# Two stages of a fused transformer kernel find their small constants, first context tiles and first weights already in place

### Which function is being tuned?

```python
x = x + attention(layernorm(x), ctx)        # 16 heads of 128, q and k rms-normed, Wo 2048 -> 512
x = x + ffn0(layernorm(x))                  # Hadamard-rotated gated FFN, inner 2048
x = x + ssm(ctx, z=layernorm(x))            # state-space layer over 512 channels, 16 states
x = x + experts(layernorm(x))               # 16 experts, top 2, and a shared one

def ffn0(x):
    x = fwht(x * SU_ug) / 64
    up, gate = x @ W_up.T * (Ws[:2048] * 64), x @ W_gate.T * (Ws[2048:] * 64)
    x = fwht(silu(gate) * up * SU_dp) / 64
    return x @ W_down.T * (Wscale_dp * 64)

def ssm(h, z):                              # per channel e, state n, time t
    u = silu(causal_conv4(in_proj @ h) + conv_b)
    dt, Bm, Cm = split(x_proj @ u)
    delta = softplus(dt_proj @ dt + dt_bias)
    state[t] = state[t-1] * exp(delta[t] * A) + delta[t] * u[t] * Bm[t]
    return (sum_n state * Cm + D * u) * silu(z)
```

### Which lines change?

A new object, Bridge, holds tiles that live through attention, preparation and mixing: the identity, the Hadamard block, nine small constants, the two context tiles (which are also the first two gate/up weight tiles of mixing) and a raw tile. Attention loads the ten strided constants, in its pairs 1 to 7, the input projection, and the context of batches 0 and 1 for preparation; preparation loads the first two gate/up weights. Preparation no longer normalizes first: the input projection, the first input products and W_down go first, the reciprocal root is taken by one power on GpSimd instead of 14 small VectorE steps, and the normalization of the four row tiles is spread over the first four steps of the main loop.

```diff
 # attention, sync queue
-                    if i + 2 < PAIRS * B:
-                        sp.wait_ge(s_v, 2 * i + 2)
...
-                        load_ctx(i + 2)
+                    sp.wait_ge(s_v, 2 * i + 2)
...
+                    load_ctx(i + 2)
+                    if b == B - 1 and 1 <= hp:
+                        for to, src in strided[hp - 1::PAIRS - 1]:
+                            sp.dma_start(to, src, allow_slow_non_contiguous=True).then_inc(s_strided, 16)
+                    if b == 1 and hp == PAIRS - 1:
+                        sp.wait_ge(s_w, 2 * PAIRS)
+                        sp.dma_start(raw[:, 0:ET * CD].rearrange("p (t d) -> p t d", t=ET),
+                                     in_proj.rearrange("(t p) d -> p t d", p=P)).then_inc(s_inproj, 16)
 # the bridge
+        self.gu = [m.sb(f"gu{i}", [P, 2, 2, KD, P], F32R) for i in range(2)]
+        self.raw = m.sb("raw", [P, 4 * DIM])
+    def ctx(self, i):
+        return self.gu[i][:, :, :, :, :].rearrange("p a b k n -> p (a b k n)").rearrange("p (h k s) -> p h k s", h=2, k=KC)
 # preparation, sync queue
+                def load_gu(i):
+                    sp.wait_ge(s_x, ET * (B - 1 + i))
+                    sp.dma_start(bridge.gu[i][:, :, :, :, :].bitcast(F32), guT[i]).then_inc(s_gu, 16)
...
-                sp.dma_start(in_raw, in_proj.rearrange("(t p) d -> p t d", p=P)).then_inc(s_iin, 16)
-                sp.dma_start(ident_sb[:, :], ident).then_inc(s_ident, 16)
-                sp.dma_start(had_f[:, :], had).then_inc(s_hin, 16)
...
                 load_down(0)
                 sp.dma_start(x_raw[:, :], x_proj).then_inc(s_in, 16)
                 sp.dma_start(dt_raw[:, :, :], dt_proj.rearrange("(t p) r -> p t r", p=P)).then_inc(s_in, 16)
-                load_ctx(0)
...
                 load_down(1)
-                load_ctx(1)
                 load_down(2)
...
                 store_u(2)
+                load_gu(0)
...
                 store_u(3)
+                load_gu(1)
 # preparation, TensorE
-                pe.wait_ge(s_ident, 16)
-                pe.wait_ge(s_iin, 16)
                 turn_input(0)
-                turn(0)
                 turn_input(1)
-                turn(1)
-                turn(2)
+                turn_rank()
                 turn_down(0)
-                turn_rank()
-                turn(3)
                 turn_dt()
...
                     if s + 3 < DN:
                         turn_down(s + 3)
+                    if s < TB:
+                        turn(s)
 # preparation, ScalarE: norm(s) before u(s), norm_out(s) after down_hi(s + 3), for s < 4
 # preparation, GpSimd
+                pool.tensor_tensor(rstd[:, :], var_eps[:, :], power[:, :], ALU.pow).then_inc(s_root, 1)
 # preparation, VectorE
-                spread()
-                dve.wait_ge(s_hin, 16)
-                dve.tensor_copy(had_r[:, :], had_f[:, :]).then_inc(s_had, 1)
-                signed_hadamard()
...
-                input_lo(0)
-                scale_down(0)
-                input_lo(1)
-                down_lo(0)
-                down_lo(1)
+                dve.tensor_copy(had_r[:, :], had_f[:, :]).then_inc(s_had, 1)
+                dve.tensor_scalar(dsc[:, :], dscale[:, :], INTER ** -0.5, None, ALU.mult).then_inc(s_dsc, 1)
+                input_lo(0)
+                input_lo(1)
+                dve.wait_ge(s_dsc, 1)
+                scale_down(0)
+                spread()
+                down_lo(0)
+                shifts()
+                down_lo(1)
+                signed_hadamard()
 # mixing, sync queue
                 load_delta(0)
                 load_du(0)
                 load_rows(0)
-                load_gu(0)
                 for i in range(1, ET):
                     load_delta(i)
                     load_du(i)
-                load_gu(1)
                 load_rows(1)
                 load_gu(2)
```

More of the change, by code:

```diff
@@ L101, in split_product, with stage_attention @@
     return pe.matmul(out, ll, rh, start=False, stop=stop)
[L104 to L119, removed]
+def stage_attention(nc, xs, x, ctx, xT, ctxT, Wq, Wk, Wv, Wo, gq, gk, W_gate, W_up, guT, Wg, Wu, Wd, split_w, ident, in_proj, bridge, strided):
     D = P
@@ L134, in stage_attention @@
     with Scope(nc, "att") as m:
-        ident_sb = m.sb("ident", [P, P])
+        ident_sb, raw = bridge.ident, bridge.raw
         ones = m.sb("ones", [P, 1])
@@ L143, in stage_attention @@
         xn = m.sb("xn", [P, 2, KD, S], F32R)
-        cxs = [m.sb(f"cx{i}", [P, 2, KC, S], F32R) for i in range(2)]
+        cxs = [bridge.ctx(i) for i in range(2)]
         kn = m.sb("kn", [P, TB, HP, D])
@@ L187, in stage_attention @@
         s_nst, s_cst = [m.sem(f"norm_stored{b}") for b in range(B)], [m.sem(f"ctx_stored{b}") for b in range(B)]
+        s_strided, s_inproj = m.sem("strided_in"), m.sem("in_proj_in")
         s_gain, s_ones, s_whi = m.sem("gain"), m.sem("ones_set"), m.sem("first_w_hi")
@@ L331, in _ @@
                 sp.wait_ge(s_est, 16 * PAIRS * B)
+                sp.wait_ge(s_strided, 16 * len(strided))
+                sp.wait_ge(s_inproj, 16)
+                for i in range(2):
+                    sp.wait_ge(s_cx[i], 16 * PAIRS * B // 2)
                 sp.wait_ge(s_fst, 16 * (PAIRS * B + 1))
@@ L949, in hadamard_sign @@
     return -1 if bin(i & j).count("1") % 2 else 1
-class Scales:
+class Bridge:
     def __init__(self, m, steps):
         self.ident = m.sb("ident", [P, P])
+        self.had = m.sb("had", [P, P])
         self.wsc = m.sb("wscale", [P, 2 * steps])
@@ L960, in __init__ @@
         self.skip = m.sb("skip", [P, ET])
+        self.su = m.sb("su", [P, KD])
+        self.dscale = m.sb("dscale", [P, KD])
+        self.taps = m.sb("taps", [P, ET, TAPS])
+        self.conv_b = m.sb("conv_b", [P, ET])
+        self.dt_b = m.sb("dt_b", [P, ET])
+        self.gu = [m.sb(f"gu{i}", [P, 2, 2, KD, P], F32R) for i in range(2)]
+        self.raw = m.sb("raw", [P, 4 * DIM])
+    def ctx(self, i):
+        return self.gu[i][:, :, :, :, :].rearrange("p a b k n -> p (a b k n)").rearrange("p (h k s) -> p h k s", h=2, k=KC)
 STATES = 16
@@ L965, with stage_prep @@
 ET = DIM // P
-def stage_prep(nc, xs, uT0, hs, wdT, W_down, Wscale_dp, SU, ctxT, in_proj, conv_w, conv_b, x_proj, dt_proj, dt_bias,
-               u_d, delta_d, du_d, bc_d, ident, had, scales, Wscale_ug, SU_dp, A_log, skip):
+TAPS = 4
+def stage_prep(nc, xs, uT0, hs, wdT, W_down, ctxT, x_proj, dt_proj, u_d, delta_d, du_d, bc_d, guT, bridge):
     INTER = W_down.shape[1]
@@ L977, in stage_prep @@
     NX = RANK + 2 * STATES
-    TAPS = conv_w.shape[1]
     SC = DIM ** -0.5
@@ L981, in stage_prep @@
     with Scope(nc, "prep") as m:
-        ident_sb = scales.ident
-        had_f = m.sb("had_f", [P, P])
+        ident_sb, had_f, su, dscale = bridge.ident, bridge.had, bridge.su, bridge.dscale
+        taps, cb, db, half = bridge.taps, bridge.conv_b, bridge.dt_b, bridge.raw
         had_r = m.sb("had", [P, P], F32R)
-        su = m.sb("su", [P, KD])
-        dscale = m.sb("dscale", [P, KD])
         dsc = m.sb("dsc", [P, KD])
@@ L989, in stage_prep @@
         dT = m.sb("dT", [P, 2, 2, DIM], F32R)
-        half = m.sb("half", [P, INTER])
         x_raw = m.sb("x_raw", [NX, DIM])
@@ L995, in stage_prep @@
         dtT = m.sb("dtT", [RANK, DIM])
[L996 to L999, removed]
+        cx = [bridge.ctx(i) for i in range(2)]
         conv = [m.sb(f"conv{i}", [P, S]) for i in range(CONVS)]
@@ L1009, in stage_prep @@
         var_eps = m.sb("var_eps", [P, TB])
-        guess = m.sb("guess", [P, TB])
-        newton = m.sb("newton", [P, TB])
+        power = m.sb("power", [P, TB])
         rstd = m.sb("rstd", [P, TB])
         shift = m.sb("shift", [P, TB])
-        in_raw = relu[0][:, :, 0:CD]
+        in_raw = bridge.raw[:, 0:ET * CD].rearrange("p (t d) -> p t d", t=ET)
         normed = [relu[1][:, i, :] for i in range(2)]
@@ L1020, in stage_prep @@
         ps_t, ps_r, ps_n = m.ps("down_turned", [P, DIM]), m.ps("down_rotated", [P, DIM]), m.ps("first_turned", [P, DIM])
-        s_dsin, s_ident, s_hin, s_su, s_in, s_iin = (m.sem(f"{n}_in") for n in ("dscale", "ident", "had", "su", "weights", "in_proj"))
-        s_scales = m.sem("scales_in")
+        s_in, s_gu = m.sem("weights_in"), m.sem("gate_up_in")
+        s_power, s_var, s_root = m.sem("power_done"), m.sem("var_done"), m.sem("root_done")
         s_had, s_hs, s_dsc = m.sem("had_rounded"), m.sem("had_signed"), m.sem("dscale_done")
@@ L1124, in _ @@
                 sp.wait_ge(s_wst, 16 * KD)
-                sp.wait_ge(s_scales, 16 * 4)
+                sp.wait_ge(s_gu, 16 * 2)
             @block.tensor
@@ L1173, in turn_rank @@
                 def turn_rank():
-                    pe.wait_ge(s_in, 16 * 5)
+                    pe.wait_ge(s_in, 16 * 2)
                     pe.wait_ge(s_tl, KC)
@@ L1187, in channels @@
                     b, t = divmod(n, ET)
-                    if t == 0:
-                        pe.wait_ge(s_cx[b % 2], 16 * (b // 2 + 1))
```

(57 more changed lines are left out.)

34 lines of the change are left out of this document (5 added, 29 removed).

### What does the profiler show before the change?

How to read it: one execution, slowest core, us unless ns; L and a number is a source line. 1 busy time by engine, 2 the same in 40 slices (tenths; PEclk the granted TensorE clock), 3 DMA queues, 4 the chain that set the end, 5 groups by cost and what they waited for, 6 DMA issues and landing times. The chain is left out here.

```text
span 2477.7 us, 31987 instructions
## 1 busy us (share of the span) xinstructions
PE 2260.7 (91%) x10784; PEld 1745.7 (70%) x10784; DVE 1768.8 (71%) x3390; ACT 1291.6 (52%) x2246; POOL 1366.2 (55%) x1107
## 2 busy tenths in 40 slices
PE   5899999999999999999695899899899986999994
PEld 4788888888888888888551666566566554777773
DVE  7676776777677676766585898898898996634344
ACT  3555555554555555555475766766766653223331
POOL 2444444444444444444185887997998993233331
PEclk9999999999999999999897999999999997899997
DMA  7655555464645545452446766565565532369865
GB/s 298 239 192 197 183 183 200 154 217 170 218 161 194 193 172 206 158 204 107 161 139 232 250 190 208 166 209 180 174 206 176 188 107 89 120 225 347 335 216 194
DMA packets 148066, 480.77 MB, mean 194 GB/s; under 512 B 24577, under 2 KB 61697, under 8 KB 124481
## 3 DMA queue, kind: packets, MB, share of 16 engines
q1 hardware_dynamic: 138208, 449.78, 51.7%
q0 software_dynamic: 7520, 24.74, 2.8%
q10 hardware_dynamic: 2176, 4.19, 0.4%
HBM read 361.19 MB, written 117.47 MB: 193 GB/s over the span
## 5 line engine op out<-in xcount | busy, mean ns | idle before, releaser
L671 POOL TENSOR_SCALAR att_probs<-att_probs,att_recip 128x512 f32<-128x512 f32 x256 | 179.2, 703 | 377.3 <-DVE att_recip L765 377.3
L1918 POOL TENSOR_TENSOR mix_drive<-mix_du,mix_rows 128x512 f32<-128x512 f32 x256 | 326.5, 1282 | 36.8 <-DMA mix_rows<-bc_d 9.4
L1989 DVE TENSOR_TENSOR_SCAN mix_state<-mix_state,mix_drive 128x512 f32<-128x512 f32 x256 | 312.9, 1222 | 42.4 <-POOL mix_drive L1918 30.1
L563 ACT ACTIVATE att_probs<-att_s,att_bias,att_rq 128x512 f32<-128x512 f32 x256 | 199.9, 781 | 226.9 <-DVE att_bias L761 226.6
L1772 ACT ACTIVATE mix_state<-mix_delta,mix_a 128x512 f32<-128x512 f32 x256 | 175.9, 690 | 217.8 <-DVE mix_drive L2000 188.0
L1903 POOL TENSOR_TENSOR mix_y<-mix_y,mix_drive 128x512 f32<-128x512 f32 x180 | 230.7, 1282 | 46.5 <-DVE mix_drive L2000 46.3
L1682 PE MATMUL mix_down<-mix_wd,mix_hT 128*128 128x512 f32 x512 | 233.9, 600 | 7.7 <-DVE residual_x L2020 7.7
L569 ACT CAST att_pT<-att_pt 128x512 fp32r<-128x512 f32 x256 | 143.6, 591 | 174.1 <-PE att_pt L385 169.5
L760 DVE TENSOR_REDUCE att_nmax<-att_s 128x1 f32<-128x512 f32 x256 | 174.8, 683 | 62.8 <-PE att_s L101 62.7
L801 DVE TENSOR_TENSOR att_pT<-att_pt,att_pT 128x512 fp32r<-128x512 f32 x256 | 170.1, 685 | 65.0 <-ACT att_pT L569 58.3
L1682 PEld LDWEIGHTS mix_down<-mix_wd,mix_hT 128*128 128x128 f32 x512 | 98.1, 192 | 110.1 <-issue 96.1
(11 more groups left out here) (384 smaller groups left out, 6670.8 us busy)
## 6 DMA issues: line engine op xcount, KB each, us to landing
mix_gu<-guT SPq DMA_DIRECT2D x64, 1024.0 KB, 8.3
att_xn<-normT SPq DMA_DIRECT2D x31, 2048.0 KB, 8.6
split_w<-att_expert_w SPq DMA_DIRECT2D x32, 1536.0 KB, 6.4
lead_w<-split_w SPq DMA_DIRECT2D x16, 3072.0 KB, 12.1
mix_rows<-bc_d SPq DMA_DIRECT2D x128, 256.0 KB, 5.0
att_cx<-ctxT SPq DMA_DIRECT2D x30, 1024.0 KB, 8.6
guT<-att_ffnT SPq DMA_DIRECT2D x32, 512.0 KB, 6.1
mix_wd<-wdT SPq DMA_DIRECT2D x16, 1024.0 KB, 7.9
```

Source lines behind the costliest of these rows:

```text
L563: act.activation(probs[:, n, :], ps_s[n % 2][:, :], ACT.Exp, bias=bias[:, n:n + 1], scale=rq[:, n:n + 1], accum_out=sums[:, n:n + 1]).then ...
L671: pool.tensor_scalar(probs[:, n, :], probs[:, n, :], recip[:, n:n + 1], 1.0, ALU.mult, ALU.mult).then_inc(s_pn, 1)
L1918: pool.tensor_tensor(drive[q % RING][:, :], du[i % DUS][:, :], rows[g % ROWS][:, 0, :], ALU.mult).then_inc(s_drive, 1)
L1989: dve.tensor_tensor_scan(h[:, :], h[:, :], drive[q % RING][:, :], 0.0, ALU.mult, ALU.add).then_inc(s_scan, 1)
```

### How fast was the old version?

| what | value |
|---|---|
| time, median of 3 runs | 2483.26 us (2483.11 to 2485.51) |
| profiled execution | 2479.53 us, span 2477.7 us |
| busy over the span | TensorE 91%, VectorE 71%, GpSimd 55%, ScalarE 52% |
| last addition of attention (VectorE) starts | 1211.15 us, takes 0.69 us |
| preparation: first instruction | 1213.12 us |
| preparation: last work | 1346.0 us (1345.31 + 0.69) |
| mixing: first instruction | 1351.18 us |
| mean DMA busy share, 100 to 1200 us | 49.7% for the main queue |
| load of one 1024 KB piece of W_down, issue to landing | 5.4 us median |

### What happened to the run time?

Change in run time: -0.31%.

The changed kernel takes 2476.67 us in the median (2471.92 to 2480.55 over 13 runs), the kernel before 2483.26 us (2479.57 to 2489.57 over 13 runs). The ratio is 0.9969 with a 95% interval of 0.9959 to 0.9979: 7.7 us less, between 5.2 and 10.2 (the two medians by themselves differ by 6.6 us). That is faster by 0.31%, in the range of the prediction and about 3 us short of the 10.8 us that it named.

What follows compares the result with a forecast made beforehand. Bulk work stays unchanged; time moves only at two barriers where engines idle for loads and a serial start. 2483.3 - 6.7 (preparation) - 4.5 (mixing) + 0.7 (delayed prefetches) = 2472.8, named as 2472.5 us; range 2465 to 2479.

Steps and rivals of the forecast that it cites:

- the two places: Barriers at the start of preparation and of mixing, where engines idle for loads and a serial start; only there time moves.
- The first convolution 6.7 us sooner: Start of preparation: with early loads and the new order, the first convolution starts near 1228.4 instead of 1235.11, 6.7 us earlier.
- the input product: Preparation, before the signed Hadamard blocks: comes at about 1225, after the low half of W_down at 1223.5.
- the first piece of W_down: Preparation: lands near 1218.5 and is scaled by 1219.8, before statistics of some 3 us.
- That the loop keeps this gain: Preparation's main loop: the 6.7 us gained at the first convolution enters the sum in full.
- the four moved normalizations: Preparation's loop steps, bounded by VectorE: ScalarE has room for the four normalizations, so nothing is counted.
- Mixing's start 4.5 us sooner: Start of mixing: gate weights off the queue bring the third scan, at 1370.8 before, about 4.5 us earlier.
- the second delta would come 2.6 us sooner: Start of mixing: taking the gate weights off the queue brings later deltas 2.6 us forward.
- the silu would no longer be late: Start of mixing, ScalarE: the gate product's silu, which held ScalarE before the third scan, is freed.
- TensorE's start, 17 us earlier: Mixing: TensorE's head start is worth no more, as VectorE and TensorE are nearly full (93.85 and 98.19 of 100 us).
- The 0.7 us charged for the strided loads in attention: Attention, DMA half busy: strided loads running beside it delay prefetches, costing 0.7 us.
- The strongest way to a slower kernel: Attention: strided loads delay activation loads in seven iterations by 2.5 us each, 17.5 us against 11.2, giving 2489.6; slower 0.05.

### Why was the prediction right, and where it was off?

**The direction and the two places were right.** The change makes the kernel 7.7 us faster (ratio 0.9969, 0.9959 to 0.9979) because two stages start sooner. First, preparation: from the last addition of attention to the first convolution it took 23.96 us before and 17.24 after. Second, mixing: from its first instruction to the last product for the down projection it took 681.74 us before and 677.64 after. From the last addition of attention to the end of mixing the two profiles differ by 8.5 us. With either half of the change to preparation taken out the whole gain in time was gone (ratios 1.0004 and 0.9996).

**The first convolution 6.7 us sooner: right, to a tenth.** The forecast followed the new program order with the durations of the old trace and put it 17.25 us (1228.4 - 1211.15) after the last addition. Its steps hold too: counted so, the input product was due after 13.9 us and came after 14.06. One step had some luck. It let the first piece of W_down land 5.4 us after its issue; that figure is the median of the loads and stores of that tile in the kernel before, and its four loads alone had 6.8. In the changed kernel VectorE began to work on that piece 5.4 us after its issue (1212.38 to 1217.74), as nothing large stood before it in the queue.

The runs added what the forecast did not say: neither half of the change, as built here, does this alone. With the early loads and the old order of work the convolution started after 23.91 us, since four normalizations stood in front of it in every engine's program. With the new order and the loads back in preparation it started after 22.22 us, since TensorE waited 5.55 us for the input projection and 5.01 us for a 2 KB vector, which stood behind a 1024 KB tile and which a shared semaphore made it wait for. With a semaphore of its own for what TensorE uses, the new order might give more than these 1.7 us; that was not run. Nor was the root taken on GpSimd parted from the order: by VectorE's rows it is up to 1.6 of the 6.7 us. Both kernels ran as long as the kernel before (ratios 1.0004 and 0.9996, intervals across 1), although both had their gate weights early. The gain comes from the two together: a start that leaves the waits out of the program order, and data that are there for it. The Trainium skill, page "DMA: Bandwidth & Descriptors", section "Rules for kernel authors", advises to issue a load early and to wait on its semaphore late; this case agrees for the input projection, but the 23.91 us show that early data were worth nothing here while the order waited for something else.

**That the loop keeps this gain: this term was too large.** The prediction carried 6.7 us unchanged to the end of preparation. From the last addition to mixing's first instruction the changed kernel took 135.64 us and the kernel before 140.03: 4.4 us were left. The largest single loss, 1.4 us, is at the ninth convolution: it starts 5.01 us behind the eighth, where before it was 3.61. The windows of the changed kernel on either side show why (PE, PEld, DVE, ACT and POOL busy, then PEclk, the granted TensorE clock as a share of 2.4 GHz):

```profile
core 0: us, PE busy (x) PEld busy (x) DVE busy (x) ACT busy (x) POOL busy (x), PEclk, DMA share, GB/s
1255.60:1258.60 3.00, 2.46 (x9) 1.01 (x8) 2.89 (x5) 2.36 (x5) 2.86 (x2) 1.00 0.00 0
1258.60:1261.60 3.00, 3.00 (x8) 2.22 (x9) 2.90 (x5) 1.57 (x3) 3.00 (x2) 0.57 0.92 271
```

TensorE's granted clock falls from 1.00 to 0.57, that is to 1.2 GHz for most of the second window, and the 128x512 product takes 0.63 us instead of 0.39; VectorE then waits 1.31 us for what TensorE and ScalarE hand it. In the kernel with the constants loaded four times, which has the same preparation, the same stretch ran at full clock:

```profile
1259.40:1262.40 3.00, 3.00 (x14) 1.92 (x12) 2.89 (x5) 2.45 (x5) 3.00 (x2) 1.00 0.98 289
```

In the window before it TensorE was as busy there as in the changed kernel (2.47 against 2.46 of 3 us). There the gap was 3.61 us again, as it was in the kernel with two extra loads in mixing, whose preparation is the same too. With four times the constants preparation took 134.03 us, 6.0 less than before: of the 6.6 us that it had won at the first convolution (17.36 against 23.96) it kept nearly all, and from the first convolution to the last it took 76.85 us against 76.79 before. So the 1.4 us are not work that the change adds to the loop, and the four moved normalizations cost nothing that these profiles show; the loss goes with where the clock falls, which differs between executions. A second loss is in the profile of every kernel but the one before: from the last convolution to mixing's first instruction they take 39.7 us or more, and both profiles of the kernel before 39.28. Its cause, worth about 0.5 us, is open.

**Mixing's start 4.5 us sooner: right in mechanism, too low at the third scan and near the mark at the end.** The forecast said that the second delta would come 2.6 us sooner, without 1024 KB ahead of it, and that the silu would no longer be late. The delta came 3.4 us sooner and the silu lost its wait of 2.08 us; the third scan came 5.4 us sooner, 4.5 of it were left at VectorE's second product for the down projection, which waited 1.03 us for TensorE, and 4.1 at the end of mixing. That the end comes so near the 4.5 is in part luck: the forecast was 0.9 us low at the scan and took none of the loss behind it. With the gate weights loaded late again, the third scan was back at 19.86 us and mixing at 682.14. With them in place and two idle 1024 KB loads at the old places in the queue the third scan came after 17.24 us, so some 3 us belong to the queue and a little over 2 to the weights. TensorE's start, 17 us earlier (12.1 counted from mixing's first instruction), was indeed worth no more: it stood 6.04 us for VectorE's first product.

**The 0.7 us charged for the strided loads in attention: not found.** With the constants loaded about four times over, attention's last addition started at 1211.08 us, and with none at 1211.63; in the kernel before it did at 1211.15 and at 1209.43. Counted from a store issued just before the first of these loads would go out, the last addition came after 892.58 us in the changed kernel, 892.60 with four times the loads, and 892.70 and 892.67 in the kernel before. The strongest way to a slower kernel, 2.5 us for each of seven iterations, is refuted with it: four times the loads should have cost over 40 us, and that kernel ran at 0.9937 of the one before it. The Trainium skill, page "DMA: Bandwidth & Descriptors", section "Rules for kernel authors", says that a strided or non-contiguous last dimension lowers to one descriptor per element; the trace agrees in kind, 28000 more packets under 512 B for three more copies, and shows that beside attention, with its queue 49.7% busy, they cost nothing that can be seen.

**The sum.** The terms, 6.7 and 4.5 gained and 0.7 lost, make 2472.8 us; the prediction named 2472.5, 10.8 less than before, with no reason for the last 0.3. The run gave 2476.67, or 7.7 less by the ratio. In the profiled pair the two gains are 4.4 and 4.1 us in place of 6.7 and 4.5, so 2.3 us of the difference are seen in preparation behind its first convolution and 0.4 in mixing. The rest is within what the interval (5.2 to 10.2 us) leaves open, and stages that the change does not touch move as much: the expert stage took 253.7 and 256.9 us in two profiles of the unchanged kernel, and 258.1 in that of the changed one. Whether any of that follows from the change stays open.

### What carries over to other kernels?

Plan early loads and the order of the work together: ask of each engine's program what it waits for last at the start of a stage, and move the load and the work that stands in front of it; here each alone, as built, was worth at most 1.7 us and both 6.7. Look also at what a semaphore counts: one that an engine needs for two loads and that counts five held it 5.01 us. A prefetch also pays by what it takes out of the queue: of 5.4 us at the start of mixing some 3 came from loads of 256 KB that no longer stood behind one of 1024 KB. Expect less than the whole gain at the head of a stage to reach its end when the loop behind it sometimes runs TensorE at half clock: 4.4 of 6.7 us in one profile, 6.0 of 6.6 in another.

### What did the runs show of the hardware?

A small load can be the late one when it stands behind a large one: in the kernel with the late loads a 2 KB vector, issued 1.6 us after a 1024 KB tile on the same queue, ended a wait of 5.01 us. In the changed kernel the strided loads take about as long as the context tile issued ahead of them, or longer. Issues of attention, with KB each and us to landing:

```profile
bridge_gu<-ctxT SPq DMA_DIRECT2D x32, 1024.0 KB, 8.7
...
bridge_wscale<-in_L_ffn_Wscale_ug SPq DMA_DIRECT2D x1, 16.0 KB, 11.3
bridge_dt_b<-in_L_xattn_dt_proj_b SPq DMA_DIRECT2D x1, 2.0 KB, 10.9
```

That is more the place in the queue than the load itself. With the constants loaded four times, three of the four copies of two such vectors go out only after the load ahead of them has landed, and the medians are far lower:

```profile
bridge_conv_b<-in_L_xattn_conv_b SPq DMA_DIRECT2D x4, 2.0 KB, 2.1
...
bridge_dt_b<-in_L_xattn_dt_proj_b SPq DMA_DIRECT2D x4, 2.0 KB, 2.6
```

The fourth copy of the second vector, directly behind another load, took 10.8 us.

The place where TensorE's clock falls moves between kernels whose preparation is nearly the same, and moves the stage by microseconds: preparation took 134.03 us in the kernel with the constants loaded four times and 139.25 in the one with the gate weights late. In the latter the clock stood at 0.50 in both windows below, 54 to 64 us after its first convolution; in the former the same two windows had 0.66 and 1.00, with TensorE busy all through in both kernels. The windows of the kernel with the late gate weights:

```profile
1284.30:1288.30 4.00, 4.00 (x11) 3.12 (x12) 3.19 (x5) 1.29 (x3) 3.92 (x3) 0.50 0.04 10
1289.30:1294.30 5.00, 5.00 (x11) 2.75 (x10) 4.87 (x3) 1.94 (x4) 4.92 (x2) 0.50 0.25 105
```

And its VectorE, which waited 3.64 us behind these windows; the gap from the fourteenth convolution to the fifteenth was 7.93 us there and 4.21 in the other kernel, 3.7 of the 5.2 us:

```profile
1306.93 0.69 DVE L1402 TENSOR_TENSOR prep_dT<-prep_down_turned,prep_dT 128x512 fp32r<-128x512 f32 x1 [3.64 <-ACT prep_dT L1263]
```

The Trainium skill, page "TensorE: Matmul & The Clock Gate", section "Part 1: The HAM clock gate", says that the place of the change varies from run to run, because what looks at the activity is not started with the kernel; the traces agree in that the half clock came at 31 us after the first convolution in one kernel and not in two others with the same program there. That page of the Trainium skill gives half a microsecond for the variation once matmuls run on end; here a fall came in one execution and stayed away in two, and the gap to the next convolution was 1.4 us longer with it.
